# A LayerNorm, linear-attention and mixture-of-experts layer: routed rows fetched further ahead, entry lists built in slab 6, and normalised rows turned by DMA

## The diff under test

Five things change together. (1) The entry lists: the one-hot tables, two for each of eight groups of 8 columns, are made by GpSimd instead of VectorE, in small operations of 128 and 69 columns; VectorE keeps the product with the payload; all eight groups and their sums lie in slab 6, where they were spread over slabs 6 and 7, and the entries are final at the first unit of slab 7 instead of the last. (2) Routed rows have 8 gather buffers instead of 4 and 6 buffers for turned rows and hidden values instead of 4; gathers run 7 tiles ahead (3 before), turns 4 ahead (2 before), and the first four turns are issued in slab 7. (3) The output matmuls of a routed tile follow its hidden matmuls by 3 tiles instead of 2. (4) The normalised rows of output tiles 6 to 31 are turned by a DMA transpose from the sync queue straight into `xT`; TensorE's 8 transposes and ScalarE's eviction stay for tiles 0 to 5 only. Normalised rows get 4 buffers instead of 2. (5) GpSimd's first three weight loads now stand behind its one-hot work.

```diff
+    N_L = NSUB - 2
+    SUM_U = {j: j - 2 for j in range(2, 8)}
+    SUM_Y = {1: 6, 4: 7}
+    G_AHEAD, T_AHEAD, LAG = 7, 4, 3
...
-        oneh = sb("oneh", [128, 8 * NR], BF16)
+        oneh = [sb(f"oneh{i}", [128, 8 * NR], BF16) for i in range(2)]
...
+        lnc = lnb + [t[:] for t in sel]
...
-        xg = [xT_v[:, i, 0:DM] for i in range(4)]
+        xg = [xT_v[:, i, 0:DM] for i in range(8)]
+        xgT = [... for i in range(6)]
+        hr = [... for i in range(6)]
+        hT = [... for i in range(6)]
...
 # sync queue
+                    j = i - 1
+                    if NPRO <= j < NT:
+                        y.wait_ge(s_norm, NT + j + 1)
+                        y.dma_start_transpose(out=xT_v[:, :, j*128:(j+1)*128], in_=lnc[j % 4]
+                                              ).then_inc(s_lnt[j % 4], 16)
...
+                    if n == NSUB - 1:
+                        for m in range(T_AHEAD):
+                            turn_rows(m)
                     xo_store(n, 0)
...
                 for n in range(NR):
-                    if n + 2 < NR:
-                        turn_rows(n + 2)
+                    if n + T_AHEAD < NR:
+                        turn_rows(n + T_AHEAD)
                     turn_hidden(n)
...
 # GpSimd
+                g.wait_ge(s_slot, 1)
+                for q in range(8):
+                    if q >= 2:
+                        g.wait_ge(t_list, q - 1)
+                    for m in range(8):
+                        ins = g.tensor_scalar(out=selA[q % 2][:, m, :], in0=iota,
+                                              scalar1=rowv[:, 8*q+m:8*q+m+1], scalar2=None,
+                                              op0=OP.is_equal)
+                    ins.then_inc(g_sel, 1)
+                    for m in range(8):
+                        ins = g.tensor_scalar(out=oneh_v[q % 2][:, m, :], in0=iota[:, 0:NR],
+                                              scalar1=tilev[:, 8*q+m:8*q+m+1], scalar2=None,
+                                              op0=OP.is_equal)
+                    ins.then_inc(g_sel, 1)
...
                 for n in range(NR):
-                    if n > 0 and n + 3 < NR:
-                        rows(n + 3)
+                    if n > 0 and n + G_AHEAD < NR:
+                        rows(n + G_AHEAD)
...
-                    if n > 1 and nxt(n - 2) is not None:
-                        g.wait_ge(t_y, Y_R0 + 2 * (n - 1))
-                        weights(nxt(n - 2), 2)
+                    if n >= LAG and nxt(n - LAG) is not None:
+                        g.wait_ge(t_y, Y_R0 + 2 * (n - LAG + 1))
+                        weights(nxt(n - LAG), 2)
...
 # TensorE
+                def rows_turned(j):
+                    if j < NPRO:
+                        t.wait_ge(s_lnT, NT + j + 1)
+                    else:
+                        t.wait_ge(s_lnt[j % 4], 16 * turned(j))
...
-                    if 2 <= i < NT + 2:
+                    if 2 <= i < NPRO + 2:
                         transposes(NT + i - 2)
                     if 3 <= i < NT + 3:
                         j = i - 3
-                        t.wait_ge(s_lnT, NT + j + 1)
+                        rows_turned(j)
...
                 for n in range(NR):
                     routed_h(n)
-                    if n >= 2:
-                        routed_y(n - 2)
+                    if n >= LAG:
+                        routed_y(n - LAG)
...
 # VectorE
-                def list_part(k):
+                def list_values(q):
                     ms = slice(8 * q, 8 * q + 8)
+                    v.wait_ge(g_sel, 2 * (q + 1))
+                    v.tensor_tensor(
+                        out=selB[q],
+                        in0=oneh_v[q % 2].unsqueeze(2).to_broadcast([128, 8, NV, NR]),
+                        in1=pay_v[:, ms, :].unsqueeze(3).to_broadcast([128, 8, NV, NR]),
+                        op=OP.mult).then_inc(s_sel, 1)
...
+                        if n == N_L:
+                            list_values(j)
+                        if n == N_L + 1 and j == 0:
                             list_entries()
...
 # ScalarE
-                    if 2 <= i < NT + 2:
+                    if 2 <= i < NPRO + 2:
                         evict(NT + i - 2)
```

More of the change, by code:

```diff
@@ L104, in build_program, with turned @@
     assert GL == 8 and N_G + 2 < NSUB
[L105 to L110, removed]
+    N_L = NSUB - 2
+    SUM_U = {j: j - 2 for j in range(2, 8)}
+    SUM_Y = {1: 6, 4: 7}
+    G_AHEAD, T_AHEAD, LAG = 7, 4, 3
+    def turned(j):
+        return sum(1 for k in range(NPRO, j + 1) if k % 4 == j % 4)
     def place(n, k):
@@ L126, in build_program @@
         pay = sb("pay_sb", [128, NT * 2 * NV], BF16)
-        rowv, tilev = sb("rowv", [128, NT * 2], BF16), sb("tilev", [128, NT * 2], BF16)
-        oneh = sb("oneh", [128, 8 * NR], BF16)
+        rowv, tilev = sb("rowv", [128, NT * 2], F32), sb("tilev", [128, NT * 2], F32)
+        oneh = [sb(f"oneh{i}", [128, 8 * NR], BF16) for i in range(2)]
         ent = sb("ent_sb", [128, NR], I32)
@@ L188, in build_program @@
         pay_v = pay[:].rearrange("p (m k) -> p m k", k=NV)
-        oneh_v = oneh[:].rearrange("p (m j) -> p m j", m=8)
+        oneh_v = [o[:].rearrange("p (m j) -> p m j", m=8) for o in oneh]
         ident, tri, ones = cbf[:, 0:128], cbf[:, 128:256], cbf[:, 256:384]
         iota = cbf[:, 384:512]
+        lnc = lnb + [t[:] for t in sel]
         selA = [sel[i][:].rearrange("p (m r) -> p m r", m=8) for i in range(2)]
@@ L196, in build_program @@
                 for g in range(8)]
-        xg = [xT_v[:, i, 0:DM] for i in range(4)]
-        xgT = [xT_v[:, i, DM:2*DM].rearrange("p (c t) -> p c t", c=KC) for i in range(4)]
-        hr = [xT_v[:, 4 + i, 0:DM] for i in range(4)]
-        hT = [xT_v[:, 4 + i, DM:2*DM].rearrange("p (c t) -> p c t", c=KC) for i in range(4)]
+        xg = [xT_v[:, i, 0:DM] for i in range(8)]
+        xgT = [xT_v[:, i, DM:2*DM].rearrange("p (c t) -> p c t", c=KC) for i in range(6)]
+        hr = [xT_v[:, i, 2*DM:3*DM] for i in range(6)]
+        hT = [xT_v[:, i, 3*DM:4*DM].rearrange("p (c t) -> p c t", c=KC) for i in range(6)]
         lists = rt[:, 0:NV*NR].rearrange("p (k j) -> p k j", k=NV)
@@ L230, in build_program @@
         s_x1st = [sem(f"s_x1st{i}") for i in range(2)]
-        s_ln2st = [sem(f"s_ln2st{i}") for i in range(2)]
+        s_ln2st = [sem(f"s_ln2st{i}") for i in range(4)]
+        s_lnt = [sem(f"s_lnt{i}") for i in range(4)]
         s_conv = sem("s_conv")
         s_fc = [sem(f"s_fc{i}") for i in range(3)]
-        s_sel, t_list, s_ent = sem("s_sel"), sem("t_list"), sem("s_ent")
+        s_slot, g_sel, s_sel = sem("s_slot"), sem("g_sel"), sem("s_sel")
+        t_list, s_ent = sem("t_list"), sem("s_ent")
         s_we = [[sem(f"s_we{a}{j}") for j in range(3)] for a in range(2)]
-        s_xg = [sem(f"s_xg{i}") for i in range(4)]
+        s_xg = [sem(f"s_xg{i}") for i in range(8)]
         s_yst = sem("s_yst")
-        s_xgT = [sem(f"s_xgT{i}") for i in range(4)]
-        s_hT = [sem(f"s_hT{i}") for i in range(4)]
+        s_xgT = [sem(f"s_xgT{i}") for i in range(6)]
+        s_hT = [sem(f"s_hT{i}") for i in range(6)]
         s_xo = [sem(f"s_xo{i}") for i in range(4)]
@@ L310, in xo_store, with turn_rows, turn_hidden @@
                                 ).then_inc(s_xost[tt], 16)
+                def turn_rows(n):
+                    y.wait_ge(s_xg[n % 8], 16 * (n // 8 + 1))
+                    if n >= 6:
+                        y.wait_ge(t_h3, U_R0 + 2 * (n - 5))
+                    y.dma_start_transpose(out=xgT[n % 6], in_=xg[n % 8]
+                                          ).then_inc(s_xgT[n % 6], 16)
+                def turn_hidden(n):
+                    y.wait_ge(s_hb, U_R0 + 2 * (n + 1))
+                    if n >= 6:
+                        y.wait_ge(t_y, Y_R0 + 2 * (n - 5))
+                    y.dma_start_transpose(out=hT[n % 6], in_=hr[n % 6]
+                                          ).then_inc(s_hT[n % 6], 16)
                 for i in range(NPRO):
@@ L399, in _ @@
                     convert(15 + k)
+                for p in range(4):
+                    g.wait_ge(s_ln2st[p], 16 * (NT // 4))
+                    g.wait_ge(s_lnt[p], 16 * turned(NT - 4 + p))
+                g.wait_ge(s_slot, 1)
+                for q in range(8):
+                    ms = slice(8 * q, 8 * q + 8)
+                    if q >= 2:
[10 more added lines that the diff above has]
+                    ins.then_inc(g_sel, 1)
                 w_bound = g.snap(g.to_reg(NE * 128 - 1), min_val=0, max_val=NE * 128 - 1)
@@ L412, in rows @@
                 def rows(n):
-                    if n >= 4:
-                        g.wait_ge(s_xgT[n % 4], 16 * (n // 4))
+                    if n >= 8:
+                        g.wait_ge(s_xgT[(n - 8) % 6], 16 * ((n - 8) // 6 + 1))
                     j = ORD[n]
                     g.indirect_dma_start(
-                        out=xg[n % 4], out_offset=None, in_=ln2_hbm[:, :],
```

(102 more changed lines are left out.)

20 lines of the change are left out of this document (removed).

## The computation

```python
def _L0_ffn_ref(x, gate_w, gate_b, ew1, ew2, ew3, fc1, fc2, fc3):
    xt = x.reshape(-1, 1024)
    probs = sigmoid(xt @ gate_w.T + gate_b)          # 6 experts
    w, idx = top_k(probs, 2)                         # each token goes to 2 of them
    w = w / (sum(w, -1, keepdims=True) + 1e-08)
    ge = sum(one_hot(idx, 6) * w[..., None], axis=1)
    y = zeros_like(xt)
    for e in range(6):
        h = silu(xt @ ew1[e].T) * (xt @ ew3[e].T)
        y = y + ge[:, e:e + 1] * (h @ ew2[e].T)
    z = silu(xt @ fc1.T) * (xt @ fc2.T) @ fc3.T      # the shared expert, every token
    return y + z

x = x + attention(layernorm(x))    # additive attention with Wq, Wk, Wv, Wr
x = x + ffn(layernorm(x))          # output; x is float32, 8 x 4096 x 1024
```

## Where the time went without the edit

| what | value |
|---|---|
| time, median of 3 runs | 1653.34 us (1653.21 to 1694.12) |
| profiled execution, its own time | 1648.02 us |
| its span on the slowest core (core 0) | 1646.4 us |
| spans of the 8 cores | 1625.7 to 1646.4 us |
| granted TensorE clock, 8 cores | 0.967 to 0.972 of full speed |
| busy, share of the span | TensorE 91%, VectorE 44%, GpSimd 25%, ScalarE 22% |
| TensorE idle before line 673 (routed hidden), ended by a DMA transpose `xT<-xT` | 50.3 us in 3 waits, longest 23.4 |
| TensorE idle before line 484 (transposes), ended by ScalarE line 1113 | 26.1 us in 11 waits, longest 12.8 (none of them from 385 to 850 us) |
| TensorE idle before line 595 (shared hidden), ended by ScalarE line 1193 | 16.9 us in 5 waits (11.6 us in 4 from 385 to 850 us) |
| TensorE idle before line 689 (routed output), ended by a weight load | 6.4 us in 1 wait |
| last PE transpose of line 484 starts at | 690.0 us |

### One profiled run, no edit

The page is one execution under the profiler, slowest core; times in us unless marked ns, Lnnn a source line. Parts: engine busy times, 40 slices in busy tenths (PEclk is TensorE's granted clock), DMA queues, the critical chain, the costliest instruction groups (busy, mean ns, idle before and its releaser), DMA issues.

```text
span 1646.4 us, 22884 instructions; the slowest of 8 cores (1625.7 to 1646.4 us)
## 1 busy us (share of the span) xinstructions
PE 1504.6 (91%) x7667; PEld 692.0 (42%) x7667; DVE 716.7 (44%) x1291; ACT 362.3 (22%) x541; POOL 414.8 (25%) x378
## 2 busy tenths in 40 slices
PE   4999999868998999989958999996999997999994
PEld 2444444334443444434423444442444443444441
DVE  4998777443554556466721222221222222222221
ACT  4888233132231222211101111110111110111110
POOL 1000000000000000001012555543555543555542
PEclk9999999999999999999988999997999998999997
DMA  9999999897699777999665777799887899877785
GB/s 203 222 210 155 166 111 110 116 256 165 210 200 268 173 211 200 179 177 195 222 207 100 128 129 128 120 264 204 137 128 125 124 266 233 140 134 126 110 186 101
DMA packets 247426, 281.50 MB, mean 171 GB/s; under 512 B 180751, under 2 KB 181135, under 8 KB 244624
## 3 DMA queue, kind: packets, MB, share of 16 engines
q0 software_dynamic: 72352, 146.94, 52.1%
q1 hardware_dynamic: 170352, 124.70, 32.2%
q10 hardware_dynamic: 4608, 8.39, 1.5%
HBM read 612.03 MB, written 115.87 MB: 442 GB/s over the span
## 4 chain that ended last, share of the span: by engine, by line
PE 71%; DMA 13%; DVE 8%; issue 5%; ACT 1%; DVEq 0%; POOL 0%; SPq 0%; ACTq 0%; POOLq 0%
PE PH L673 13%; PE PC L673 13%; PE PA L493 7%; PE PY L689 6%; PE PY L614 5%; PE PC L493 5%; DMA xT<-xT 5%; PE PH L595 5%; PE PH L604 4%; PE ptb L689 3%; PE rt L689 3%; DMA out<-xo,ent_sb 3%; DMA x_cache<-xc 2%; DVE wbuf L765 2%; PE PA L563 2%
## 5 line engine op out<-in xcount | busy, mean ns | idle before, releaser
L406 POOL DMA_INDIRECT w<-we_cache,widx x172 | 172.6, 1004 | 328.8 <-PE PC L673 80.3
L673 PE MATMUL PH<-w,xT 128*128 128x512 bf16 x824 | 199.7, 386 | 50.5 <-DMA xT<-xT 50.3
L493 PE MATMUL PA<-w,xT 128*128 128x512 bf16 x1024 | 234.7, 382 | 3.6 <-DVE w L777 3.6
L1193 ACT ACTIVATE h1s<-PH 128x512 f32<-128x512 f32 x119 | 71.0, 596 | 756.1 <-PE PH L673 555.8
L1030 DVE TENSOR_TENSOR xT<-h1s,PH 128x512 bf16<-128x512 f32 x69 | 47.5, 688 | 364.2 <-PE PH L673 355.4
L673 PE MATMUL PC<-w,xT 128*128 128x512 bf16 x824 | 197.1, 382 | 0.0
L493 PEld LDWEIGHTS PA<-w,xT 128*128 128x128 bf16 x1024 | 98.1, 98 | 120.2 <-issue 9.3
L673 PEld LDWEIGHTS PH<-w,xT 128*128 128x128 bf16 x824 | 81.2, 99 | 151.8 <-issue 57.8
L689 PE MATMUL PY<-w,xT 128*128 128x512 bf16 x560 | 128.2, 382 | 6.4 <-DMA w<-we_cache,widx 6.4
L430 POOL DMA_INDIRECT out<-xo,ent_sb x69 | 110.4, 1601 | 82.5 <-DMA out<-xo,ent_sb 61.9
L673 PEld LDWEIGHTS PC<-w,xT 128*128 128x128 bf16 x824 | 81.4, 99 | 99.9 <-issue 4.8
(11 more groups left out here) (141 smaller groups left out, 1601.8 us busy)
## 6 DMA issues: line engine op xcount, KB each, us to landing
xc<-x SPq DMA_DIRECT2D x64, 512.0 KB, 9.4
x_cache<-xc SPq DMA_DIRECT2D x32, 512.0 KB, 10.6
xo<-x_cache SPq DMA_DIRECT2D x32, 512.0 KB, 7.9
out<-xo SPq DMA_DIRECT2D x32, 512.0 KB, 6.2
we_cache<-ew1t POOLq DMA_DIRECT2D x6, 2048.0 KB, 38.0
we_cache<-ew3t POOLq DMA_DIRECT2D x6, 2048.0 KB, 40.9
we_cache<-ew2t POOLq DMA_DIRECT2D x6, 2048.0 KB, 43.9
ln_cache<-xc ACTq DMA_DIRECT2D x32, 256.0 KB, 9.2
```

Source lines behind the costliest of these rows:

```text
L406: g.indirect_dma_start(out=wb[3 * a + m][:, :], out_offset=None, in_=we_hbm[m][:, :], in_offset=IOA(ap=widx[:, j:j+1], axis=0), bounds_che ...
L493: ins = t.matmul(dst[:, h*512:(h+1)*512], xT_v[:, c, i*128:(i+1)*128], wv[w][:, c, h*512:(h+1)*512], start=(c == 0), stop=(c == KC - 1))
L673: ins = t.matmul(banks[half], xgT[n % 4][:, c, :], wv[3 * a + m][:, c, half*512:(half+1)*512], start=(c == 0), stop=(c == KC - 1))
L1193: s.activation(out=h1s[u % 2][:], in_=H1[b], func=AF.Silu).then_inc(s_silu, 1)
```

## Timing with the edit

Change in run time: +3.9%.

The changed kernel took 1721.47 us (median of 4 runs, 1711.4 to 1734.64), where the kernel before, beside it on the same chip, took 1653.28 us. The ratio of the two is 1.0386, with a 95% interval from 1.0303 to 1.0469: slower by about 4%. (Ratios, and the spreads between cores further down, are of the executions left when those are set aside in which one die, cores 0 to 3 or 4 to 7, ran longer at a lower granted clock, or which took over 1.5% more than the fastest of their kernel.) The profiled execution took 1727.91 us; its slowest core is core 6 with a span of 1726.4 us, and the eight spans run from 1669.5 to 1726.4 us, where they ran from 1625.7 to 1646.4 us before.

The account below looks back on a forecast made before the run. TensorE was taken to bound the kernel wherever it is not waiting. Gains of 20, 16, 4 and 11 us make 51, against a charge of 10: 1653 - 51 + 10 = 1612 us, with 1582 to 1652 in 8 of 10.

Parts of the forecast that it names:

- The charge of 10 us for lists and turns: Slabs: 10 us set against the gains, for all eight lists in slab 6 and 26 new DMA turns together.
- gains of 51 us: Whole kernel: 20 us first routed wait, 16 us changes of expert, 4 us restarts, 11 us transposes leaving TensorE.
- The lists: Slab 6: VectorE's 3.0 us product per unit waits for 16 small GpSimd operations with two buffers; within the 10 us.
- The rival named in the prediction: Slab 6: GpSimd operations near 1 us stall it 40 us, weights hold first routed tile; about 1660 us, no own chance.
- The turns: Shared phase: 26 new turns join DMA engines 0.82 busy, and a late one holds the gate matmul; within the 10 us.
- TensorE's 11 us from 208 transposes: Output tiles 6 to 31: 26 x 8 transposes leave TensorE, 0.43 us per eight, saving 11 us together.
- 20 us from the first routed wait: Start of routed tiles: lists 40 us earlier and turns four tiles ahead take 20 of the 22.9 us wait.
- 16 us at the two changes of expert: Routed stage, 1070-1132 and 1340-1400 us: 16 of 28 us of waits given back; weights set the rest.
- 4 us for restarts: TensorE after waits: less idling saves slow restarts, eight matmuls taking 3.57 us instead of 1.73; some 4 us in all.

## Review

### Why the prediction was wrong

The prediction was 1612 us, faster; measured was 1721 us, a ratio of 1.0386 to the kernel before. The main cause is the slab stage, the part in which TensorE runs the shared expert: it took 75 us longer (554.4 instead of 479.0 us, medians of the cores). It divides by what each part measured:

| part of the 75.4 us | us | from |
|---|---|---|
| rows turned by DMA | 36.9 | slab stage 517.5 us with TensorE's transposes back |
| one-hot tables on GpSimd | 29.0 | a further fall to 488.5 us with VectorE's tables back as well |
| all lists in one slab, and the rest | 9.5 | 488.5 less 479.0 us |

Put back in the other order the tables make 24.6 us and the turns 41.3. By single slabs the two do not mix: the transposes alone bring slab 4 back from 89.3 to 53.3 us, the tables alone slab 6 from 90.0 to 61.4.

- **The charge of 10 us for lists and turns**, the one term that the prediction set against its gains of 51 us, is the step that failed. The prediction named both costs and worked out a price for neither. In this split the two parts cost 65.9 us; with the rest of the list work, 75.4.
- **The lists.** The prediction saw that VectorE would wait for 16 small GpSimd operations with two buffers, but its sum had only the time of VectorE's own product, 3.0 us. GpSimd's operations took 0.6 us for 128 columns and 0.46 us for 69, 8.1 us a group and 10.6 us beside the product, while TensorE needs 3.45 us for a unit's hidden matmuls and some 1.3 us for a sum. The chain from GpSimd over VectorE to the sums set the pace of slab 6: on the slowest core TensorE was busy 40 of 67 us there. With two VectorE operations a group, 1.9 us, the sums started every 5.5 us. The rival named in the prediction, lists stalling slab 6 by 40 us from GpSimd operations of near 1 us, was right in kind and size, though not in the price: slab 6 took 43.8 us longer, 28.6 of it from tables made in operations of 0.46 to 0.60 us and 15.2 from eight groups in one slab; slab 7 gave 3.6 back. Its 1660 us were still too low, because it held nothing for the turns.
- **The turns.** The prediction read the DMA share from 620 to 690 us, 0.82, and judged a late turn by that. Slab 4 reaches beyond that window, and from 690 to 735 us the share was 1.03 in the kernel before too (core 0: us, busy us of PE, PEld, DVE, ACT, POOL, granted clock, DMA share, GB/s):

```profile
690.00:735.00 45.00, 42.61 (x215) 19.35 (x212) 27.24 (x67) 8.79 (x12) 0.83 (x1) 1.00 1.03 172
```

  Up to slab 4 the turns cost core 0 one gate wait, of 3.9 us. In slab 4 the last three weight conversions begin: a turn on the chain of core 6 took 32 us to land, the one before it 21 us to be issued, and three gate matmuls waited 33 us on core 0. With the conversions moved behind the last turn the slab stage was 25.6 us shorter.
- **TensorE's 11 us from 208 transposes** were the right price of the work (in the kernel before, eight of them kept TensorE for 0.44 us) and did not come through: from the first slab to the start of slab 4 core 0 needed 282.0 us instead of 285.8, and the median core 283.5 instead of 283.9.
- **20 us from the first routed wait** was right. The lists were final early enough: with tables and transposes put back and the old short look-ahead, so that only the earlier lists and first turns were left, the routed stage was 22 us shorter in the median (774.1 instead of 796.1 us), and the first wait fell from 20.2 to 24.4 us to at most 7.0. In the changed kernel it was at most 2.8 us on seven cores. On core 6 a wait of 16.4 us for weights stood before the second routed tile; why these loads, issued when the hidden matmuls of the slabs end, were late on that core alone was not settled.
- **16 us at the two changes of expert, and 4 us for restarts,** came on some cores and not in the time. Over the whole routed stage the waits for turns, 44.5 to 50.3 us on the cores of the kernel before (20.2 to 24.4 of them the first one), became waits for weights: 14.7 to 19.2 us on five cores of the changed kernel, and 31, 50 and 34 us on cores 5, 6 and 7. The prediction worked out the gain on one core, and the time is that of the slowest of eight. With tables and transposes put back, the deep look-ahead took 0.994 of the time before and the old short one 0.9925: the depth bought nothing that these runs can tell. It left the median of the routed stage where it was (775.1 and 774.1 us) and nearly doubled the spread between cores (41.6 us instead of 23.2). What the 4 us for restarts came to was not measured apart.

Put together: in the traced execution the routed stage won 31 to 46 us on five cores and lost 10 on the slowest, against 73 to 81 us lost in the slabs of every core. Why one core waits over 30 us longer for weights than another was not settled; no experiment took the weight loads apart.

### What to carry to other kernels

Work moved to an idle engine has a price there: take it from a row of that engine, or count it by operations and not by elements, before it goes into a chain that the main engine waits for. A transfer that replaces work of the main engine is only as good as its landing time in the busiest moment of the transfer engines; look there, not at the average. And where the slowest of eight cores sets the time, judge a deeper look-ahead by the slowest core: here it gave the median core nothing and widened the spread.

### What the runs showed of the hardware

- GpSimd needed 0.60 us for a comparison of 128 columns (median of 64) and 0.46 us for one of 69, where VectorE compared 1024 columns in one operation of 1.22 us. Beside a VectorE product with two inputs in the on-chip memory, a group of eight comparisons of 128 columns took 7.18 us instead of 4.65, and one of them up to 3.14 us, as long as the product. The Trainium skill, "SBUF — State Buffer", section "Who interferes with whom", says that a VectorE instruction with two inputs in that memory contends with a GpSimd instruction that reads it, that the ports they share are locked for one of them, and that the order of issue decides who waits; the trace agrees: of one such group the operation that began 0.45 us after the product, at 813.48 us on core 0, took the 3.14 us and ended 0.47 us after it, while those before and behind it took their 0.60.
- The 26 turns of 256 KB on core 6 landed after 3.5 us at the least, 12.6 us in the median and 41.8 us at the most; the longest fell beside three conversions of 2 MB. With the last three conversions moved behind the turns, the longest took 29.2 us. The median landing of a store of x1 of 512 KB was 22.7 us on core 6 from 640 to 735 us (4 stores), and 8.2 us from 360 to 700 us. The Trainium skill, "DMA: Bandwidth & Descriptors", section "Queues, rings and completion order", says that each DMA engine goes round the queues it has work for, packet by packet. The fall of the waits with the conversions moved agrees with that, but no run shows the order of packets.
- While the DMA engines were full (a share of 1.02 from 656 to 730 us), issuing one DMA transpose held the sync queue of core 6 for 21 us, and with it the loads and stores behind it; of its 26 turns the shortest issue took 1.28 us and the median 3.1 us. On the other cores the longest took 20 to 24 us.
